# The last two tiles of an adaptive FFN kernel, both in a middle and an outer band

**Trace summary.** How to read it: one execution, slowest core, us unless ns; L and a number is a source line. 1 busy time by engine, 2 the same in 40 slices (tenths; PEclk the granted TensorE clock), 3 DMA queues, 4 the chain that set the end, 5 groups by cost and what they waited for, 6 DMA issues and landing times.

```text
span 182.3 us, 3428 instructions
## 1 busy us (share of the span) xinstructions
PE 175.9 (96%) x1248; PEld 171.4 (94%) x1248; DVE 111.9 (61%) x388; ACT 84.9 (47%) x182; POOL 95.5 (52%) x81
## 2 busy tenths in 40 slices
PE   7899979999999999999999999999999999999993
PEld 6487979999999999999999999999999999999992
DVE  2588967777555565665555656655556656655583
ACT  3855675774334543543345534543355445432400
POOL 8595654555444455554444455554444555546550
PEclk9999999999999999999999999999999999999999
DMA  6991004344333343443333434443334434221113
GB/s 172 362 328 74 18 14 131 116 129 135 99 102 93 112 129 120 129 131 117 94 99 97 129 124 124 129 129 100 102 80 126 133 117 129 76 72 58 58 61 115
DMA packets 18896, 21.26 MB, mean 117 GB/s; under 512 B 9272, under 2 KB 10168, under 8 KB 18880
## 3 DMA queue, kind: packets, MB, share of 16 engines
q1 hardware_dynamic: 10384, 18.91, 32.2%
q10 hardware_dynamic: 8496, 2.14, 5.5%
HBM read 10.82 MB, written 8.39 MB: 105 GB/s over the span
## 4 chain that ended last, share of the span: by engine, by line
PE 92%; ACT 4%; DVE 1%; ACTq 1%; issue 0%; POOL 0%; POOLq 0%
PE ps_o L592 56%; PE ps_y L577 15%; PE ps_o L603 12%; PE ps_o L658 2%; PE ps_o L539 1%; PE ps_o L533 1%; PE ps_o L565 1%; ACT L339 1%; ACTq L314 1%; ACT y_hi L292 1%; PE ps_o L618 1%; PE ps_o L573 1%; ACT mixm L196 1%; PE ps_o L664 0%; PE ps_y L547 0%
## 5 line engine op out<-in xcount | busy, mean ns | idle before, releaser
L255 POOL TENSOR_TENSOR xs<-xs,ab_row 128x512 f32<-128x512 f32 x32 | 40.9, 1279 | 71.4 <-ACT ab_row L301 70.0
L592 PE MATMUL ps_o<-proj_hi,y_hi 128*128 128x324 f32 x240 | 58.0, 323 | 0.0
L592 PE MATMUL ps_o<-proj_lo,y_hi 128*128 128x324 f32 x240 | 55.1, 310 | 0.0
L592 PE MATMUL ps_o<-proj_hi,y_lo 128*128 128x324 f32 x240 | 55.0, 310 | 0.0
L258 POOL TENSOR_TENSOR xs<-xs,b_base 128x512 f32<-128x512 f32 x32 | 41.7, 1303 | 4.6
L592 PEld LDWEIGHTS ps_o<-proj_hi,y_lo 128*128 128x128 f32 x240 | 40.2, 188 | 0.0
L483 DVE TENSOR_TENSOR xs<-ps_o,xs 128x512 f32<-128x512 f32 x30 | 20.7, 691 | 31.5 <-PE ps_o L603 31.5
L301 ACT ACTIVATE ab_row<-csum,abias 128x512 f32<-128x512 f32 x32 | 23.2, 726 | 35.5 <-issue 35.4
L592 PEld LDWEIGHTS ps_o<-proj_lo,y_hi 128*128 128x128 f32 x240 | 39.7, 189 | 0.0
L592 PEld LDWEIGHTS ps_o<-proj_hi,y_hi 128*128 128x128 f32 x240 | 39.3, 189 | 0.0
L292 ACT CAST y_hi<-ps_y 128x512 fp32r<-128x512 f32 x31 | 18.2, 587 | 44.9 <-PE ps_y L577 44.8
(11 more groups left out here) (99 smaller groups left out, 167.0 us busy)
## 6 DMA issues: line engine op xcount, KB each, us to landing
xs<-x_in_dram SPq DMA_DIRECT2D x32, 256.0 KB, 3.0
out_dram<-xs SPq DMA_DIRECT2D x30, 256.0 KB, 2.0
proj_raw<-proj_dram SPq DMA_DIRECT2D x4, 388.0 KB, 4.2
gT_parts<-g_parts ACTq DMA_TRANSPOSE x28, 2.3
lb_raw<-lora_b_dram SPq DMA_DIRECT2D x1, 256.0 KB, 5.6
b_base<-b_row_dram SPq DMA_DIRECT2D x1, 256.0 KB, 6.5
cond_sb<-cond_dram SPq DMA_DIRECT2D x1, 205.0 KB, 2.6
out_dram<-xs ACTq DMA_DIRECT2D x2, 81.0 KB, 1.8
```

Of the source, the lines that this page charges most:

```text
L255: nc.gpsimd.tensor_tensor(xs[:, t, :], xs[:, t, :], ab_row[:, t % 2, :], ALU.add).then_inc(x_ab_done, 1)
L592: mm = nc.tensor.matmul(ps_half(t, h), a[:, t % 2, c, :], b[:, c, h, :], start=(m < 2), stop=(m >= 6 * C - 2), skip_group_check=True)
```

**Starting point.**

| what | value |
|---|---|
| time, median of 3 runs | 184.4 us (184.36 to 184.43) |
| profiled execution: its own time, its span | 184.21 us, 182.3 us |
| TensorE busy, share of the span | 175.9 us, 96% |
| chain that ended last, share of TensorE | 92% |
| granted TensorE clock | 1.0 of full speed, 9 in every slice |
| in the chain: 6 LoRA matmuls of 256 columns | 0.71 us |
| in the chain: LoRA of the middle band (3 of 188), of the outer (3 of 324) | 0.36 us, 0.45 us |
| in the chain: 12 band matmuls of 324 columns | 1.82 us |
| from issue to landing, stores of 81 KB (half of the outer band) | 1.8 us |
| from issue to landing, 128 KB on ScalarE's queue (the kernel's last store) | 2.2 us |

**Computes.**

```python
# x: 128 x 32 x 512.  Mixing, then a base layer with a routed low-rank part, then the residual.
agg_w = einsum('bk,koi->boi', att, weight)           # att: softmax of a small MLP of cond_128
y = einsum('boi,bih->boh', agg_w, x) + (att @ bias_k)[:, :, None]
base_out = y @ W_base.T + b_base
weights = sparsemax(y @ W_router.T + b_router)       # 8 experts
h = einsum('bsd,edr->bser', y, lora_A)               # rank 16
x = x + base_out + einsum('bser,bse,ero->bso', h, weights, lora_B)
```

**Modification.** Tile 30 is banded like tile 31. TensorE's order from the last whole tile on becomes: middle band of 30 (with the transpose of tile 29's gate after 5 of its 12 matmuls), LoRA of 29, middle band of 31 (the transpose of 30's gate after 6), outer band of 30 with its two LoRA parts, the transpose of 31's gate, 6 outer matmuls of 31, LoRA of 31's middle, the other 6, LoRA of 31's outer. Tile 30 is stored as one DMA of 256 KB; tile 31 in three, its middle, then the left and right parts of its outer band on the queues of SyncE and ScalarE. ScalarE scales the row of tile 30 (`scale_csum`) before it casts `y_hi` of tile 31.

```diff
+            sp.wait_ge(outer_done, 1)
+            sp.dma_start(out_t[LAST - 1], xs[:, LAST - 1, :]).then_inc(stored, 16)
+            sp.wait_ge(mid_done, 2)
+            sp.dma_start(out_t[LAST][:, QUARTER:D - QUARTER], xs[:, LAST, QUARTER:D - QUARTER]).then_inc(stored, 16)
+            sp.wait_ge(outer_done, 2)
+            sp.dma_start(out_t[LAST][:, 0:QUARTER], xs[:, LAST, 0:QUARTER]).then_inc(stored, 16)
...
             for t in range(LAST - 1):
+                if t == LAST - 2:
+                    scale_csum(t + 1)
                 if t > 0:
                     hi_y(t + 2)
...
-            act.wait_ge(half_done, 2)
-            act.dma_start(out_t[LAST - 1][:, BH:D], xs[:, LAST - 1, BH:D]).then_inc(stored, 16)
+            act.wait_ge(outer_done, 2)
+            act.dma_start(out_t[LAST][:, D - QUARTER:D], xs[:, LAST, D - QUARTER:D]).then_inc(stored, 16)
...
                 if t == LAST - 2:
-                    route(LAST, ps_small_last, route_scratch(ps_scratch_last, HALF), LAST)
+                    route_banded(LAST - 1)
...
+            lo_gT(LAST - 1, ps_gT_banded(LAST - 1), LAST)
+            route_banded(LAST)
+            finish_mid(LAST - 1)
+            lo_gT(LAST, ps_gT_banded(LAST), TILES)
+            finish_outer(LAST - 1)
+            finish_mid(LAST)
+            finish_outer(LAST)
...
-            project(LAST - 1, 0, 3 * C)
-            transpose_g(LAST - 2, ps_gT(LAST - 2), LAST - 1)
+            project_band(t, MID, ps_mid(t), 0, 5)
+            transpose_g(t - 1, ps_gT(t - 1), t)
+            project_band(t, MID, ps_mid(t), 5, 3 * C).then_inc(proj_mm, 1)
             pe.wait_ge(y_lo_done, LAST)
             pe.wait_ge(out_done, LAST - BUFS + 1)
-            project_last(MID, ps_mid_last, 0, 3 * C).then_inc(proj_mm, 1)
-            lora_out(LAST - 2)
-            project(LAST - 1, 3 * C, LORA_AT)
-            transpose_g(LAST, ps_gT_last, LAST, start=True)
-            project(LAST - 1, LORA_AT, 6 * C).then_inc(proj_mm, 1)
-            project_last(OUTER, ps_outer_last, 0, 2)
+            lora_out(t - 1)
+            project_band(LAST, MID, ps_mid(LAST), 0, 6)
+            transpose_g(t, ps_gT_banded(t), LAST, start=True)
+            project_band(LAST, MID, ps_mid(LAST), 6, 3 * C).then_inc(proj_mm, 1)
+            project_band(t, OUTER, ps_outer(t), 0, 2)
             pe.wait_ge(gT_lo_done, LAST)
-            lora_last(ps_mid_base, mid).then_inc(mid_mm, 1)
-            project_last(OUTER, ps_outer_last, 2, 10)
-            transpose_g(LAST - 1, ps_gT(LAST - 1), TILES)
-            project_last(OUTER, ps_outer_last, 10, 3 * C)
-            lora_last(ps_outer_base, outer).then_inc(outer_mm, 1)
+            lora_band(t, ps_mid_base(t), mid).then_inc(mid_mm, 1)
+            project_band(t, OUTER, ps_outer(t), 2, 3 * C)
+            lora_band(t, ps_outer_base(t), outer).then_inc(outer_mm, 1)
+            transpose_g(LAST, ps_gT_banded(LAST), TILES, start=True)
+            project_band(LAST, OUTER, ps_outer(LAST), 0, 6)
             pe.wait_ge(gT_lo_done, TILES)
-            for h in range(2):
-                lora_half(LAST - 1, h).then_inc(half_mm, 1)
+            lora_band(LAST, ps_mid_base(LAST), mid).then_inc(mid_mm, 1)
+            project_band(LAST, OUTER, ps_outer(LAST), 6, 3 * C)
+            lora_band(LAST, ps_outer_base(LAST), outer).then_inc(outer_mm, 1)
```

More of the change, by code:

```diff
@@ L141, in route_scratch, with ps_mid, ps_outer, ps_mid_small @@
             return [bank[:, first + n * E:first + (n + 1) * E] for n in range(5)]
[L144 to L149, removed]
+        def ps_mid(t):
+            return ps_out(t)[:, 0, 0:HALF]
+        def ps_outer(t):
+            return ps_out(t)[:, 1, 0:HALF]
+        def ps_mid_small(t):
+            return ps_mid(t)[:, SIDE:SIDE + 2 * SMALL].rearrange("p (h n) -> p h n", h=2)
+        def ps_mid_base(t):
+            return ps_out(t)[:, 0, 0:2 * (HALF - SIDE)].rearrange("p (h n) -> p h n", h=2)[:, :, 0:SIDE]
+        def ps_outer_base(t):
+            return ps_outer(t).rearrange("p (h n) -> p h n", h=2)
+        def ps_gT_banded(t):
+            return ps_y_all[:, t % 2, 256:256 + P]
         def mid(row):
@@ L189, in adaln_ffn_program @@
         out_mm, out_done = sem("out_mm"), sem("out_done")
-        half_mm, half_done = sem("half_mm"), sem("half_done")
         mid_mm, mid_done, outer_mm, outer_done = (sem(n) for n in ("mid_mm", "mid_done", "outer_mm", "outer_done"))
@@ L231, in _ @@
                 store(t)
-            xs_last = xs[:, LAST:TILES + 1, :].rearrange("p t d -> p (t d)")
             sp.wait_ge(mid_done, 1)
[L234 to L237, removed]
+            sp.wait_ge(outer_done, 1)
[4 more added lines that the diff above has]
+            sp.dma_start(out_t[LAST][:, 0:QUARTER], xs[:, LAST, 0:QUARTER]).then_inc(stored, 16)
+            sp.wait_ge(stored, 16 * (TILES + 2))
         @block.gpsimd
@@ L370, in _ @@
                     part_g(t)
-                scale_csum(t + 1)
+                if t < LAST - 2:
+                    scale_csum(t + 1)
                 if t not in BY_DMA:
@@ L379, in _ @@
             scale_csum(LAST)
[L380 to L387, removed]
-            act.wait_ge(half_done, 2)
-            act.dma_start(out_t[LAST - 1][:, BH:D], xs[:, LAST - 1, BH:D]).then_inc(stored, 16)
+            hi_gT(LAST - 1, ps_gT_banded(LAST - 1), LAST)
+            hi_gT(LAST, ps_gT_banded(LAST), TILES)
+            act.wait_ge(outer_done, 2)
+            act.dma_start(out_t[LAST][:, D - QUARTER:D], xs[:, LAST, D - QUARTER:D]).then_inc(stored, 16)
         @block.vector
@@ L478, in route, with route_banded, finish_mid, finish_outer @@
                                         wgt.unsqueeze(2).broadcast_to([P, E, R]), ALU.mult).then_inc(g_done, 1)
+            def route_banded(t):
+                route(t, ps_mid_small(t), route_scratch(ps_out(t)[:, 0, :], HALF), t + 1)
+            def finish_mid(t):
+                row = xs[:, t:t + 2, :].rearrange("p t d -> p (t d)")
+                dve.wait_ge(x_sum_done, t + 1)
+                dve.wait_ge(mid_mm, t - LAST + 2)
+                nc.vector.tensor_tensor(mid(row), ps_mid_base(t), mid(row), ALU.add).then_inc(mid_done, 1)
+            def finish_outer(t):
+                row = xs[:, t:t + 2, :].rearrange("p t d -> p (t d)")
+                dve.wait_ge(outer_mm, t - LAST + 2)
+                nc.vector.tensor_tensor(outer(row), ps_outer_base(t), outer(row), ALU.add).then_inc(outer_done, 1)
             def finish(t):
@@ L514, in _ @@
                     finish(t)
[L515 to L523, removed]
-            for h in range(2):
-                dve.wait_ge(half_mm, h + 1)
-                xh = xs[:, LAST - 1, h * BH:(h + 1) * BH]
-                nc.vector.tensor_tensor(xh, ps_base(LAST - 1)[:, h], xh, ALU.add).then_inc(half_done, 1)
+            lo_gT(LAST - 1, ps_gT_banded(LAST - 1), LAST)
[5 more added lines that the diff above has]
+            finish_outer(LAST)
         @block.tensor
@@ L647, in _, with project_band @@
                 mix(t + 2)
-            pe.wait_ge(y_lo_done, LAST - 1)
-            pe.wait_ge(out_done, LAST - BUFS)
-            project(LAST - 1, 0, 3 * C)
-            transpose_g(LAST - 2, ps_gT(LAST - 2), LAST - 1)
-            def project_last(cols, ps, first, last):
+            MID, OUTER = slice(1, 3), slice(0, 4, 3)
+            def project_band(t, cols, ps, first, last):
                 for m in range(first, last):
@@ L657, in project_last, with lora_band @@
                     quarters = b[:, c, :, :].rearrange("p h n -> p (h n)").rearrange("p (q n) -> p q n", q=4)
-                    mm = nc.tensor.matmul(ps, a[:, LAST % 2, c, :], quarters[:, cols, :], start=(m == 0),
+                    mm = nc.tensor.matmul(ps, a[:, t % 2, c, :], quarters[:, cols, :], start=(m == 0),
                                           stop=(m == 3 * C - 1), skip_group_check=True)
                 return mm
-            def lora_last(ps, cols):
+            def lora_band(t, ps, cols):
@@ L663, in lora_last @@
                 for n, (a, b) in enumerate(((gT_hi, lb_hi), (gT_hi, lb_lo), (gT_lo, lb_hi))):
-                    mm = nc.tensor.matmul(ps, a[:, LAST % 2, :], cols(b), start=False, stop=(n == 2), skip_group_check=True)
+                    mm = nc.tensor.matmul(ps, a[:, t % 2, :], cols(b), start=False, stop=(n == 2), skip_group_check=True)
                 return mm
-            MID, OUTER = slice(1, 3), slice(0, 4, 3)
+            t = LAST - 1
+            pe.wait_ge(y_lo_done, t)
+            pe.wait_ge(out_done, t - BUFS + 1)
```

**After the run.** New time over old: 1.0034, so close to no change.

| what | before | after |
|---|---|---|
| time, median of 7 runs each | 184.34 us (183.97 to 184.43) | 184.94 us (184.40 to 185.10) |
| ratio | | 1.0034, 95% interval 1.0019 to 1.0049 |
| span of the profiled execution | 182.33 us | 183.06 us |
| tile 30's first matmul to the issue of the last store | 169.01 to 179.78: 10.77 us | 169.20 to 180.47: 11.27 us |
| issue of the last store to the end of the span | 2.55 us | 2.59 us |

The kernel is slower by 0.34%, clear of noise. The spans, which the kept traces give to the hundredth, differ by 0.73 us. Of this 0.19 us lies ahead of the changed code, where the two programs do the same work: the first transpose on TensorE starts at 8.25 us before and at 8.43 us after, and that lead stays to tile 30.

What follows compares the result with a forecast made beforehand. TensorE was taken to bound the kernel to its end (92% of the chain of waits). +0.43 + 0.4 + 0.1 - 0.1 + 0.05 - 0.4 gave about +0.45 us, slightly reduced: 184.8 us, 8 in 10 between 184.4 and 185.1.

Steps and rivals of the forecast that it cites:

- First gap: TensorE, transpose of tile 29's gate after 5 matmuls instead of 12: its weight load waits for the gate, about +0.43 us.
- case for "not slower": Queued matmuls mostly hide the bubbles; VectorE's earlier end and shorter stores leave -0.5 us, 183.9 us; faster 0.10, within 0.2% 0.35.
- Second gap: TensorE, transpose of tile 30's gate: reached about 173.0 us, before the gate ends near 173.2; bubble about +0.4 us.
- The wait for the last gate's low part: TensorE at the end: of the 0.20 us wait for gT_lo about 0.1 stays, a term of -0.1 us.
- LoRA in bands: TensorE: LoRA split into bands costs 0.81 us instead of 0.71, a term of +0.1 us.
- The way from there to the last issue: From TensorE's end to the issue of the last stores, a term of +0.05 us.
- the store term: Kernel's end: last stores of 81 KB on two queues land in 1.8 us instead of 2.2, a term of -0.4 us.
- The six terms of the forecast: Changes in us over the kernel's last tiles: +0.43, +0.4, +0.1, -0.1, +0.05 and -0.4, given as about +0.45.
- what the forecast counted as no change: Whole kernel's time within 0.2% of the kernel before, given a chance of 0.35.

Runs made afterwards that it cites:

- second comparison: The changed kernel run again without edit, 12 runs against 35 of the kernel before (median 184.23 us): 184.52 us, ratio 1.0020 (1.0007 to 1.0033).

**Why the forecast held, and which of its terms were wrong.**

The forecast was 184.8 us (184.4 to 185.1); measured were 184.94 us against 184.34 in the first comparison, and +0.3 us over the kernel before in the second. Its direction and main mechanism were right. The price of each of the two waits was 0.1 us too high, a wait that was to stay in part vanished, and the gain from smaller last stores was not there at all. These errors leaned against each other, so that the total came out close is partly luck.

**The main cause** of the slower time is that two transposes of gates on TensorE were put ahead of the moment at which VectorE has made the gate. TensorE works in the order of its program, so it stands still with matmuls behind it that need nothing from the gate. In the trace of the changed kernel the weight loads of the transposes idle 0.38 and 0.35 us, and TensorE's pace shows gaps of 0.33 and 0.30 us. With the gates shortened by two small operations, and everything else left as changed, both gaps closed and the kernel fell from 184.52 to 183.99 us. With all the work kept and the transposes moved behind 3 more matmuls each (and the LoRA matmuls that read them as far back), it fell to 184.14 us, level with the 184.23 us of the kernel before. The two experiments leave bands and stores as they are, so these aren't the cause.

**First gap, forecast 0.43 us, measured 0.33 us.** The step was: the gate of tile 29 doesn't get ready sooner, so a transpose after 5 instead of 12 matmuls waits for it. It held, and so did the size for the weight load itself. With shortened gates the load starts together with the matmul ahead of it (both at 170.18 us); in the changed kernel that matmul starts at 169.89 us and the load at 170.31, so it is 0.42 us late. But a load that doesn't wait stands 0.14 us ahead of its own matmul (170.18 and 170.32 us), and where it waited both start at 170.31. So about 0.1 us of the load's delay never reached the pace of the matmuls. The forecast's case for "not slower" had this idea, that matmuls already queued would hide most of the waits; it was a fifth to a quarter of them.

**Second gap, forecast about 0.4 us, measured 0.30 us.** The step compared the way from a middle band's last matmul to its gate (1.94 us by the rows before, 1.94 us again in the changed kernel, from 171.37 to 173.31) with the 6 LoRA and 6 band matmuls laid over it. It held as well: the load is 0.39 us late (173.36 in place of 172.97 us), and again about 0.1 us of that doesn't reach the pace.

**The wait for the last gate's low part, forecast to shrink from 0.20 to 0.1 us, vanished.** Six outer matmuls cover the way from the last transpose through ScalarE and VectorE, just: `gT_lo` is ready at 177.91 us, and the load that reads it starts at 177.96 us with no wait shown.

**LoRA in bands, forecast +0.1 us, measured +0.07 us**: the chain gives 0.77 us for tile 30's two parts (0.31 and 0.46), against 0.71 us for its two halves before, and 0.82 against 0.81 us for tile 31.

Sum on TensorE: 0.33 + 0.30 - 0.20 + 0.07 = 0.50 us. The traces give 0.47: from tile 30's first matmul to the end of the last are 10.23 us before and 10.70 us after. The way from there to the last issue grew by 0.03 us (0.54 to 0.57), where the forecast had 0.05. Before, two additions of 256 columns (0.77 us for both) stood there, the first of them begun ahead of the last matmul's start; now one of 324 columns (0.49 us) stands behind the last matmul's end. So one addition fewer saved nothing.

**The step that failed: "they are of 81 KB on two queues: 1.8 us to landing instead of 2.2", -0.4 us.** It took two landing times of stores of unlike size and read their difference as the gain. Of the two last stores of the changed kernel SyncE's landed in 1.8 us, but ScalarE's in 2.0. And what counts is the time from the last issue to the end of the kernel: 2.55 us before, 2.59 and 2.60 us in two profiles of the changed kernel. Cutting the last 128 KB store of the kernel before into two of 64 KB on two queues left the time as it was, ratio 1.0000 (0.9987 to 1.0014), with 2.47 us from issue to end. The term is 0, within 0.1 us. The Trainium skill has a figure that would have warned: "DMA: Bandwidth & Descriptors", in the section on the anatomy of one DMA, puts a fixed part of about 2.0 us beside a part that goes with size, for another issuing path. This case's traces agree with the fixed part for SyncE's and ScalarE's queues, with 1.8 to 2.2 us to landing for stores of 64 to 256 KB. Of the part that goes with size they show little: stores of 256 KB took 2.0 us in the median, the last one of 128 KB 2.2 us.

The six terms of the forecast add to +0.48 us, which it gave as about +0.45. With the store term at 0 they add to +0.88 us, too slow: the medians moved by 0.60 and 0.29 us in the two comparisons, and the changed stretch by 0.50 us. The gaps too large by 0.2 us in all, and the wait that vanished, worth 0.1 us more than was counted, made up for most of it. That the total was nearer to the truth than its terms was luck.

**What stays open.** The size of the loss is less sure than its cause: 1.0034 in one comparison and 1.0020 in the other. The traces of the changed stretch agree on 0.50 us, but the executions of one kernel differ by more than 1 us among themselves (183.72 to 184.99 us for the kernel before), part of it set in the first 9 us: in six profiles the first transpose starts between 8.25 and 8.81 us. The second comparison lies on the edge of what the forecast counted as no change, 0.2%. Whether the earlier scaling of tile 30's row on ScalarE matters alone was not tried; the kernel with later transposes has it, and is level with the kernel before.

**What to carry to other kernels.**

Before moving an instruction forward on the engine that bounds the kernel, write down when its input is ready and how much other work stands ahead of it: slack turns into a gap, and both are in the timeline of the kernel before. Here the first transpose had 0.67 us of slack (gate ready at 170.07 us, weight load at 170.74 us), and the seven matmuls taken from ahead of it were worth 1.05 us. When a middle band comes first so that its gate is early, the reader of the gate must still stand a full gate's time behind it; here it is 1.94 us from the start of the band's last matmul. Behind 9 band and 6 LoRA matmuls the load came after 2.08 us and didn't wait; 6 and 6 were not enough, and nothing between was tried. And take the cost of a last store from the time between its issue and the kernel's end, not from a difference of landing times.

**What the runs showed of the hardware.**

From the issue of the last store to the end of the span were 2.47 to 2.60 us in all six profiles: with one last store of 128 KB (2.55), two of 64 KB on two queues (2.47), and two of 81 KB on two queues (2.59, 2.60, 2.60 and 2.54). The column that gives issue to landing, 1.8 to 2.2 us for these stores, doesn't order them.

A delay of a weight load isn't all lost: loads 0.42 and 0.39 us late (0.38 and 0.35 us of it idle time) gave gaps of 0.33 and 0.30 us in the pace of the matmuls. "TensorE: Matmul & The Clock Gate" of the Trainium skill says in its section "Architectural detail", on queue depths, that TensorE can pull weight loads ahead of matmuls in flight. The rows here agree, as loads start 0.15 us ahead of their matmuls while earlier matmuls run. Yet the load that waited for a gate held up the matmuls behind it, though they don't read it: the next band matmul started 0.50 us behind the one before the transpose (169.89 to 170.39 us), where with shortened gates it was 0.17 us (170.18 to 170.35). The granted clock stayed at its upper level, 2.4 GHz, through both gaps (1.0 of full speed in both executions), so nothing was lost to the clock.
